# One kernel of four blocks on one core: in its second attention each engine gets its own order of work, and SyncE loads the next contexts

## The chip, the core and the metric

The kernel runs on one core of one Trainium2 chip. A core has five engines, each of which takes its instructions in order and waits for the others by semaphores: PE (TensorE, matmuls and transposes), DVE (VectorE), ACT (ScalarE), POOL (GpSimd) and SP (SyncE, which here only issues DMAs). The metric is the device time of one execution in microseconds (us). Three runs of the kernel before gave 686.07, 687.10 and 689.62 us; their median is 687.1.

## The reference, cut to what matters

```python
x = x + tanh(g_xattn[0]) * L0_xattn(layernorm(x), ctx, ctx, ...)      # first attention
x = x + tanh(g_ffn[0]) * L0_ffn(layernorm(x), ...)
x = x + tanh(g_xattn[1]) * L1_xattn(ctx, layernorm(x), ...)           # second attention
x = x + tanh(g_ffn[1]) * L1_ffn(layernorm(x), ...)

def L1_xattn(x, latents, gamma_x, beta_x, gamma_l, beta_l, Wq, Wkv, Wo):   # x is the context
    xn, ln = layer_norm(x, gamma_x, beta_x), layer_norm(latents, gamma_l, beta_l)
    q = heads(ln @ Wq) * 64 ** -0.5                 # 8 heads of 64
    k = concat(rope(heads(xn @ Wk)), heads(ln @ Wk))
    v = concat(heads(xn @ Wv), heads(ln @ Wv))
    return merge(softmax(q k^T) v) @ Wo
```

There are 8 batches, each with 56 queries and a context of 1500 rows of 128 numbers, all in float32.

## The kernel before

The first attention, the first feed-forward block and their set-up fill the first part of the time. The second attention works batch by batch, in two halves each, an early and a late one. What each does stands in one list of steps (EARLY, LATE); before the change PE, DVE and ACT all walk the same two lists and take from them what is theirs. POOL's order is written out in early_c and late_c of its own block. A step is named by a letter and numbers:

- X0 to X2: PE transposes a third of the next batch's normalised context into one of two ring banks (4 transposes); ACT copies it as float16 (x_hi), DVE makes the rest (x_lo).
- K00 to K32: PE computes the keys of one pair of heads (first number, 0 to 3) for a third of the context (second number), 3 matmuls, into a ring bank; DVE reads the bank twice (rotate_c): times the cosine into kr, times the sine into ux. After the third of a pair, SP swaps the halves of ux into us by four DMAs, and POOL adds us to kr (add_c). ux and us have two buffers, so the rotation of pair a waits for the add of pair a - 2: K20 (which is j == 0 of pair 2) waits for the add of pair 0. A ring bank is free again when the step two before it in the ring has been read.
- S0 to S3: PE computes scores, heads 0 to 3 (S0, S1) or 4 to 7 (S2, S3), against the first or second half of the keys, into one set of four banks, so that each waits for the exponentials of the last. DVE takes the maximum, ACT the exponentials (E0 to E3) with it. S0 and S1 need the adds of pairs 0 and 1, S2 and S3 those of pairs 2 and 3. S0 is taken for the next batch, at the end of the late half.
- T00 to T33: PE transposes a piece of the probabilities of E0 to E3 (first number) into one bank, and ACT copies it out, so that each turn waits for the last one's copy. T13 and T33 have two transposes, the others four.
- P0 to P12: PE sums probabilities times context, one chunk of 125 rows each, 12 the latents. The late half sums the batch's own heads 0 to 3 (h = 0), the early half heads 4 to 7 (h = 1) of the batch before.
- A0, A1 and POOL's below_c and weigh_c put the two halves of the keys together; R: PE spreads the resulting weights over a bank (scale_c), ACT copies it, DVE multiplies the sum with it (finish_c; F0, F1), POOL adds the two halves (merge_c).
- H0 to H5: ACT normalises two chunks each of the context of the batch after the next, in place. POOL multiplies by gamma (gamma_c) into xn, one of two buffers, which the P of the batch before last read, and adds beta (beta_c). Before the change gamma_c of the next batch stands at the end of the late half.

ACT issues the two DMAs that load the context of the batch after the next (load_c, line 1518), at the head of the late half, and H0 waits for them.

In the profile a group of instructions is named by its line: K is L1193, X L1184, S L1254 and L1261, T L1275, P L1289, R L1299 on PE; rotation L578, x_lo L567, maximum L587, finish L596 on DVE; exponentials L1469, turn's copy L1497, R's copy L1501, H L1398, A L1482 and L1485 on ACT; gamma L882, beta L888, add L894, merge L906, below L913, weigh L920 to L932 on POOL; the swaps L777 on SP.

Of the kernel before, what the change touches and what calls it, by code (L numbers as in the profile page):

```python
# [15 lines left out]
KP = 125  # L16
# [5 lines left out]
H0, G0 = 16, 4  # L22
# [43 lines left out]
EARLY = ["X0", "S1", "X1", "T00", "X2", "P0", "K00", "T01", "P1", "E1", "K01", "T02", "P2", "K02", "P3",  # L66
         "K10", "P4", "P5", "S2", "K11", "T10", "P6", "K12", "T11", "P7", "P8", "A0", "T12", "P9", "P10", "E2",
         "T13", "P11", "P12", "R"]
LATE = ["S3", "K20", "T20", "P0", "P1", "K21", "T21", "P2", "K22", "H0", "T22", "P3", "P4", "E3", "K30", "P5",
        "H1", "S0", "K31", "H2", "T30", "P6", "P7", "K32", "H3", "T31", "P8", "P9", "E0", "H4", "T32", "P10", "P11",  # L70
        "A1", "H5", "T33", "P12", "R"]
# [33 lines left out]
def build(nc, x, ctx_in, g_xattn, g_ffn, w0q, b0q, w0k, b0k, w0v, b0v, w0o, b0o, f0w1, f0b1, f0w2,  # L105
          f0b2, gam_x, bet_x, gam_l, bet_l, w1q, w1kv, w1o, f1w, f1b, tables, cos_t, sin_t, out):
    with ExitStack() as ctx:
# [255 lines left out]
        def _(dve):  # L363
# [276 lines left out]
            def early_c(b, left=True):  # L640

                n = b.next()
                if not b.first:
                    o = Batch(b.i - 1 + b.s, 1 - b.s)
                    finish_c(o, 0, turn_at(o, LATE, "R"))
                for what in EARLY:
                    if what[0] == "S":
# [6 lines left out]
            def late_c(b, left=2):  # L654

                n = b.next()
                for what in LATE:
# [8 lines left out]
            early_c(first)  # L666
            for n in range(B - 2):
                b = batch_c_of(n)
                late_c(b)
                early_c(b.next())  # L670
                finish_c(b, 1, turn_at(b.next(), EARLY, "R"))
            o, b = Batch(B // 2 - 1, 0), Batch(B // 2 - 1, 1)
            late_c(o, left=1)
            early_c(b, left=False)
            finish_c(o, 1, turn_at(b, EARLY, "R"))
            late_c(b, left=0)
# [32 lines left out]
        def _(sp):  # L709
# [96 lines left out]
        def _(pool):  # L806
# [109 lines left out]
            def weigh_c(b, g):  # L916
# [14 lines left out]
                pool.wait_ge(weight_step, n + 4)  # L931
                pool.tensor_tensor(wdiag[g][0:ROWS], sel[0:ROWS].unsqueeze(1).broadcast_to([ROWS, 4, 2 * Q]),  # L932
# [23 lines left out]
            def early_c(b):  # L956
                add_c(b, 2)
                add_c(b, 3)
                if not b.first:
                    merge_c(Batch(b.i - 1 + b.s, 1 - b.s), 0)  # L960
                below_c(b, 0)
                beta_c(b)
                weigh_c(b, 0)

            def late_c(b, left=True):
                n = b.next()
                if left:
                    add_c(n, 0)
                if not b.first:
                    merge_c(Batch(b.i - 1 + b.s, 1 - b.s), 1)  # L970
                if left:
                    add_c(n, 1)
                below_c(b, 1)
                if left:
                    gamma_c(n)
# [390 lines left out]
        def _(act):  # L1366
# [225 lines left out]
```

## Time and profile before

| | |
|---|---|
| Median of three runs | 687.1 us |
| The profiled execution: its time, its span | 690.46 us, 688.6 us |
| Busy in the span: PE, DVE, POOL, ACT | 568.4, 475.1, 367.1, 328.1 us |
| Second attention, steady halves | 386.9 to 623.4 us |
| Its last batch | 623.4 to 659.5 us |

The span is the time from the first instruction to the last. PE is the busiest engine over the whole. A share of busy time is a mean over stages; the rows below show single stages. In the tiles' names, arena is one large buffer that holds nearly all working data, and banks is all of PSUM.

### The profile page before, as it was taken

How to read it: one execution, taken by the hardware profiler on the slowest of the kernel's cores; microseconds unless marked ns; L12 is line 12 of the kernel's file. 1: busy time of each engine (PE TensorE's matmuls, PEld its weight loads, DVE VectorE, ACT ScalarE, POOL GpSimd, SP SyncE). 2: the span in 40 equal slices, each digit the busy share in tenths (PEclk: the TensorE clock that was granted, in tenths of full speed). 3: DMA queues.
4: the chain of work that ended last, by engine and by line, in shares of the span. 5: the costliest groups of instructions: out<-in, count | busy, mean ns of one | idle time of the engine just before them, and what ended most of it. 6: DMA issues, size and time to landing. Idle time of an engine off the chain costs nothing.

```text
span 688.6 us, 11070 instructions
## 1 busy us (share of the span) xinstructions
PE 568.4 (83%) x4189; PEld 346.2 (50%) x4189; DVE 475.1 (69%) x929; ACT 328.1 (48%) x646; POOL 367.1 (53%) x279
## 2 busy tenths in 40 slices
PE   4768999999999997863777898989889897998781
PEld 2326465555646553432344565655556555665551
DVE  2893889888888997866696475767667566763115
ACT  2414565555656556450145547563564646445400
POOL 4016655766565585413356565746767464677200
PEclk9967999999999999767799899999999999999995
DMA  4536413040321230012435153352515344131000
GB/s 123 128 89 85 120 44 93 21 114 23 91 64 50 69 90 1 11 80 46 103 88 138 45 135 91 81 126 63 135 46 135 90 102 122 47 90 46 1 0 13
DMA packets 22228, 52.29 MB, mean 76 GB/s; under 512 B 8150, under 2 KB 11926, under 8 KB 22112
## 3 DMA queue, kind: packets, MB, share of 16 engines
q1 hardware_dynamic: 18804, 46.72, 27.4%
q10 hardware_dynamic: 3372, 4.88, 2.6%
q8 instruction: 33, 0.54, 0.3%
q14 instruction: 19, 0.16, 0.1%
HBM read 16.55 MB, written 0.23 MB: 24 GB/s over the span
## 4 chain that ended last, share of the span: by engine, by line
PE 54%; DVE 15%; ACT 11%; DMA 7%; issue 7%; POOL 3%; ACTq 1%; SPq 0%; POOLq 0%; DVEq 0%
PE banks L1077 7%; PE banks L1193 6%; PE banks L1039 6%; PE banks L1254 6%; PE banks L1289 5%; ACT arena L1469 5%; PE banks L1061 4%; PE banks L1275 4%; DMA ctx_nat<-in_ctx 4%; DVE arena L426 4%; PE banks L1020 3%; PE banks L1023 3%; PE banks L1299 2%; DVE arena L587 2%; ACT ctx_nat L1398 2%
## 5 line engine op out<-in xcount | busy, mean ns | idle before, releaser
L426 DVE TENSOR_REDUCE arena<-banks 112x1 f32<-112x500 f32 x192 | 123.9, 674 | 31.6 <-PE banks L1039 30.7
L578 DVE SCALAR_TENSOR_TENSOR arena<-banks,arena 128x500 f32<-128x500 f32 x192 | 128.8, 731 | 11.4 <-PE banks L1193 7.5
L894 POOL TENSOR_TENSOR arena<-arena 128x1500 f32<-128x1500 f32 x32 | 98.9, 3102 | 41.8 <-DMA arena<-arena 41.6
L849 POOL TENSOR_TENSOR arena<-arena 125x896 f32<-125x896 f32 x48 | 100.2, 2087 | 37.2 <-ACT arena L1409 35.9
L1497 ACT ACTIVATE arena<-banks 125x448 f32<-125x448 f32 (+1 forms) x112 | 57.6, 514 | 102.9 <-PE banks L1275 102.8
L1289 PE MATMUL banks<-arena 125*128 125x224 f32 x384 | 93.6, 357 | 1.4 <-DVE arena L596 1.4
L1409 ACT ACTIVATE arena<-banks 125x896 f32<-125x896 f32 x96 | 87.8, 914 | 14.6 <-PE banks L1061 14.0
L587 DVE TENSOR_REDUCE arena<-banks 120x2 f32<-120x1500 f32 (+1 forms) x32 | 57.0, 1780 | 32.9 <-PE banks L1254 23.0
L1039 PE MATMUL banks<-arena 96*112 96x500 f16 x192 | 73.7, 415 | 5.6 <-DVE arena L426 5.3
L1275 PE MATMUL banks<-ident,arena 120*125 120x120 f32 (+1 forms) x416 | 66.6, 279 | 13.1 <-ACT arena L1497 11.8
L1275 PEld LDWEIGHTS banks<-ident,arena 120*125 120x125 f32 (+1 forms) x416 | 56.7, 183 | 33.3 <-ACT arena L1497 22.2
L1289 PEld LDWEIGHTS banks<-arena 125*128 125x128 f32 x384 | 65.8, 192 | 4.9 <-ACT tmp L1501 2.1
L1193 PE MATMUL banks<-arena,wk_hi 128*128 128x500 f16 x192 | 59.7, 394 | 7.7 <-DVE arena L567 5.9
L1254 PE MATMUL banks<-arena 64*56 64x375 f32 (+2 forms) x512 | 51.8, 522 | 16.2 <-ACT arena L1469 8.0
L838 POOL TENSOR_TENSOR arena<-ident_h,arena 112x448 f16<-112x448 f16 x32 | 29.9, 934 | 62.8 <-DVE arena L439 62.8
L1469 ACT ACTIVATE arena<-banks,arena 120x750 f32<-120x750 f32 (+1 forms) x64 | 57.4, 907 | 12.0 <-DVE arena L587 12.0
L1077 PE MATMUL banks<-arena 125*32 125x224 f32 x768 | 57.8, 371 | 1.1 <-ACT arena L1409 0.8
L920 POOL TENSOR_TENSOR arena<-arena 120x4 f32<-120x4 f32 x16 | 3.3, 204 | 98.5 <-ACT arena L1485 98.5
L1061 PE MATMUL banks<-arena 128*125 128x224 f16 x384 | 55.3, 268 | 0.4 <-ACT arena L1385 0.4
L1061 PEld LDWEIGHTS banks<-arena 128*125 128x125 f16 x384 | 44.6, 140 | 14.2 <-issue 5.9
L1039 PEld LDWEIGHTS banks<-arena 96*112 96x112 f16 x192 | 24.6, 132 | 45.6 <-DVE arena L426 27.0
L1398 ACT ACTIVATE ctx_nat<-ctx_nat,arena 125x128 f32<-125x128 f32 x96 | 41.3, 486 | 3.9 <-DMA ctx_nat<-in_ctx 3.7
(181 smaller groups left out, 837.9 us busy)
## 6 DMA issues: line engine op xcount, KB each, us to landing
arena<-arena SPq DMA_DIRECT2D x128, 187.5 KB, 3.4
arena<-arena SPq DMA_DIRECT2D x96, 93.8 KB, 2.2
ctx_nat<-in_ctx ACTq DMA_DIRECT2D x6, 672.0 KB
ctx_nat<-in_ctx SPq DMA_DIRECT2D x5, 750.0 KB
arena<-in_ctx SPq DMA_DIRECT2D x2, 750.0 KB
ctx_nat<-in_ctx SPq DMA_DIRECT2D x2, 672.0 KB
ctx_nat<-in_ctx SPq DMA_DIRECT2D x3, 250.0 KB
arena<-arena SPq DMA_DIRECT2D x2, 375.0 KB, 9.9
```

The source lines that it names most:

```text
L426: dve.tensor_reduce(max3[0:112, k // 3, k % 3:k % 3 + 1], bank[0:112, 0:NB], AX.X, ALU.max)\
L578: ins = dve.scalar_tensor_tensor(out=to, in0=bank, scalar=kb[:, a:a + 1], in1=table_j[:, cols_j], op0=ALU.add, op1=ALU.mult)
L849: pool.tensor_tensor(psum[0:KP], pt[0][0:KP] if k == 1 else psum[0:KP], pt[c % RING_P][0:KP], ALU.add).then_inc(pooled, 1)
L894: pool.tensor_tensor(kr[b.s][:, a, 0:S], kr[b.s][:, a, 0:S], us[a % 2], ALU.add)\
L1039: pe.matmul(banks_of[k % len(banks_of)][0:112, 0:NB], qb[b.s][0:96, g, m * 112:(m + 1) * 112], ks[b.s][0:96, g, j * NB:(j + 1) * NB], star ...
L1061: mm = pe.matmul(st_bank[c % 2][0:KP, g // 2, (g % 2) * GQ:(g % 2 + 1) * GQ], ks[b.s][:, g, c * KP:(c + 1) * KP], qb[b.s][:, g, :], start= ...
L1077: mm = pe.matmul(acc[32 * g:32 * g + 32, min(w, 1) * GQ:(min(w, 1) + 1) * GQ], ones[0:KP, 0:32] if w else val[b.s][0:KP, c, 32 * g:32 * g ...
L1193: mm = pe.matmul(bank[:, 0:NB], w[:, cols_a], v[:, j * NB:(j + 1) * NB], start=(n == 0), stop=(n == 2))
L1254: mm = pe.matmul(score4[64 * c:64 * c + Q, 2 * r + k, 0:keys], q1[rows, a, b.n * Q:(b.n + 1) * Q], kr[b.s][rows, a, start:start + keys], s ...
L1275: mm = pe.transpose(misc[0:n, k * ROWS:(k + 1) * ROWS], prob[u % 2][0:ROWS, r, at:at + n], ident[0:ROWS, 0:ROWS])
L1289: mm = pe.matmul(acc[:, half * QUAD:(half + 1) * QUAD], xn[b.s][0:KP, c, :] if c < NC else lat_nat[0:Q, b.n, :], prob_t[0:KP, h, c, :] if ...
L1469: ins = act.activation(prob[u % 2][0:ROWS, r, 0:2 * w].rearrange("p (k w) -> p k w", k=2), score4[0:ROWS, 2 * r:2 * r + 2, 0:w], ACT.Exp, ...
```

## The change

PE keeps the lists EARLY and LATE, in a new order; ACT and DVE get lists of their own. POOL's halves are written in a new order, and two of its steps get a wait more: gamma_c, of the batch before last's P (pvc_done), and the last product of weigh_c (of R's copy). The loads of the next contexts go from ACT's queue to SP's, where they stand ahead of a batch's swaps.

```diff
-EARLY = ["X0", "S1", "X1", "T00", "X2", "P0", "K00", "T01", "P1", "E1", "K01", "T02", "P2", "K02", "P3",
...
+EARLY = ["X0", "X1", "S1", "T00", "P0", "X2", "P1", "T01", "P2", "P3", "K00", "P4", "K01", "T02", "P5", "P6",
+         "K02", "T10", "P7", "K10", "T11", "S2", "T12", "P8", "P9", "P10", "T13", "K11", "K12", "P11", "R",
+         "P12"]
-LATE = ["S3", "K20", "T20", "P0", "P1", "K21", "T21", "P2", "K22", "H0", "T22", "P3", "P4", "E3", "K30", "P5",
...
+LATE = ["S3", "T20", "P0", "K20", "T21", "K21", "P1", "P2", "T22", "P3", "K22", "P4", "K30", "T30", "P5",
+        "P6", "P7", "T31", "S0", "T32", "P8", "K31", "T33", "P9", "P10", "K32", "P11", "R", "P12"]
+ACT_EARLY = ["X0", "X1", "T00", "X2", "T01", "E1", "T02", "T10", "A0", "T11", "T12", "T13", "E2", "R"]
+ACT_LATE = ["H0", "H1", "T20", "H2", "T21", "E3", "T22", "A1", "T30", "H3", "T31", "H4", "T32", "H5", "T33",
+            "E0", "R"]
+DVE_EARLY = ["F0", "X0", "X1", "S1", "X2", "K00", "K01", "K02", "K10", "S2", "K11", "K12", "F1"]
+DVE_LATE = ["S3", "K20", "K21", "K22", "K30", "S0", "K31", "K32"]
...
+            def load_c(b):
+                sp.wait_ge(gam_done, b.n - 1)
+                for p in (slice(0, 112), slice(112, KP)):
+                    sp.dma_start(ctx_nat[b.s][p], ctx_dram[b.n][p]).then_inc(ctx_c[b.s], SEG)
+
             for n in range(1, B):
+                if n + 1 < B:
+                    load_c(batch_c_of(n + 1))
...
             def gamma_c(b):
                 pool.wait_ge(xhat_done, b.n + 1)
+                if b.n >= 2:
+                    pool.wait_ge(pvc_done, 2 * (b.n - 1))
...
+                if not b.first:
+
+                    p = Batch(b.i - 1 + b.s, 1 - b.s)
+                    pool.wait_ge(t_free, turn_at(b, EARLY, "R") + 1 if g else turn_at(p, LATE, "R") + 1)
...
             def early_c(b):
+                o = Batch(b.i - 1 + b.s, 1 - b.s)
+                beta_c(b)
                 add_c(b, 2)
+                if not b.first:
+                    merge_c(o, 0)
                 add_c(b, 3)
-                if not b.first:
-                    merge_c(Batch(b.i - 1 + b.s, 1 - b.s), 0)
                 below_c(b, 0)
-                beta_c(b)
                 weigh_c(b, 0)
 
             def late_c(b, left=True):
-                n = b.next()
+                n, o = b.next(), Batch(b.i - 1 + b.s, 1 - b.s)
+                if left:
+                    gamma_c(n)
                 if left:
                     add_c(n, 0)
-                if not b.first:
-                    merge_c(Batch(b.i - 1 + b.s, 1 - b.s), 1)
+                below_c(b, 1)
                 if left:
                     add_c(n, 1)
-                below_c(b, 1)
-                if left:
-                    gamma_c(n)
+                if not b.first:
+                    merge_c(o, 1)
                 weigh_c(b, 1)
...
-            def load_c(b):
-                act.wait_ge(gam_done, b.n - 1)
-                for p in (slice(0, 112), slice(112, KP)):
-                    act.dma_start(ctx_nat[b.s][p], ctx_dram[b.n][p]).then_inc(ctx_c[b.s], SEG)
-
             def half_c(b, slots, left=2):
 
                 o = Batch(b.i - 1 + b.s, 1 - b.s)
                 h = 1 if slots is EARLY else 0
-                if left == 2 and not h:
-                    load_c(b.next(2))
-                for what in slots:
+                for what in ACT_EARLY if h else ACT_LATE:
```

No instruction of an engine is added or taken away, apart from the waits. DVE's order changes in one place: x_lo of X1 comes ahead of the maximum S1.

POOL (GpSimd), the late half of batch 6, up to the first step of its weighing, with the semaphores waited for. L894 is the add, of pair 0 and then 1, L906 merge, L913 below, L882 gamma, L920 the first step of weighing. Before:

```order
L894 TENSOR_TENSOR arena<-arena 128x1500 [waits us_in0]
L906 TENSOR_TENSOR arena<-arena 128x2x2x56 [waits pxa_done]
L894 TENSOR_TENSOR arena<-arena 128x1500 [waits us_in1]
L913 TENSOR_TENSOR arena<-arena 120x2 [waits away_done,smax_done]
L882 TENSOR_TENSOR arena<-ctx_nat,rows 125x1536 [waits xhat_done]
L920 TENSOR_TENSOR arena<-arena 120x4 [waits away_done,exp1_done]
```

After (L892 is gamma, L904 the add, L923 below, L916 merge, L930 the weighing):

```order
L892 TENSOR_TENSOR arena<-ctx_nat,rows 125x1536 [waits pvc_done,xhat_done]
L904 TENSOR_TENSOR arena<-arena 128x1500 [waits us_in0]
L923 TENSOR_TENSOR arena<-arena 120x2 [waits away_done,smax_done]
L904 TENSOR_TENSOR arena<-arena 128x1500 [waits us_in1]
L916 TENSOR_TENSOR arena<-arena 128x2x2x56 [waits pxa_done]
L930 TENSOR_TENSOR arena<-arena 120x4 [waits away_done,exp1_done]
```

Gamma has come from the last place but one to the head, with a wait for pvc_done; the two adds stand behind it.

ACT (ScalarE), the second part of the late half of batch 5, from T30's copy to R's. L1497 copies a turn, L1469 is an exponential (x2: one pair), L1398 normalises, L1482 and L1485 are A1, L1501 copies R. Before:

```order
L1497 ACTIVATE arena<-banks 125x448
L1398 ACTIVATE ctx_nat<-ctx_nat,arena 125x128 x2
L1497 ACTIVATE arena<-banks 125x448
L1469 ACTIVATE arena<-banks,arena 120x750 x2
L1398 ACTIVATE ctx_nat<-ctx_nat,arena 125x128 x2
L1497 ACTIVATE arena<-banks 125x448
L1482 ACTIVATE arena<-arena 120x2 x2
L1485 ACTIVATE arena<-arena 120x4
L1398 ACTIVATE ctx_nat<-ctx_nat,arena 125x128 x2
L1497 ACTIVATE arena<-banks 56x224
L1501 ACTIVATE tmp<-banks 128x448
```

After, from the same copy (L1512 copies a turn, L1413 normalises, L1484 is the exponential, L1516 copies R):

```order
L1512 ACTIVATE arena<-banks 125x448
L1413 ACTIVATE ctx_nat<-ctx_nat,arena 125x128 x2
L1512 ACTIVATE arena<-banks 125x448
L1413 ACTIVATE ctx_nat<-ctx_nat,arena 125x128 x2
L1512 ACTIVATE arena<-banks 125x448
L1413 ACTIVATE ctx_nat<-ctx_nat,arena 125x128 x2
L1512 ACTIVATE arena<-banks 56x224
L1484 ACTIVATE arena<-banks,arena 120x750 x2
L1516 ACTIVATE tmp<-banks 128x448
```

E0's exponentials have come from between the copies of T31 and T32 to behind the last turn's; A1 has gone further up, out of the rows.

PE (TensorE), the end of an early half, from T12 to the first scores of the late half. L1275 is a turn, L1289 a P (x2: two of them; with raw: P12), L1299 R, L1254 the scores. Before:

```order
L1275 MATMUL banks<-ident,arena 125x120 x4
L1289 MATMUL banks<-arena 128x224 x2
L1275 MATMUL banks<-ident,arena 56x120 x2
L1289 MATMUL banks<-arena 128x224
L1289 MATMUL banks<-arena,raw 128x224
L1299 MATMUL banks<-arena,ones 128x448
L1254 MATMUL banks<-arena 56x403 x4
L1254 MATMUL banks<-arena 56x347 x4
L1261 MATMUL banks<-arena 56x56 x4
```

After (L1290 is a turn, L1304 a P, L1208 a K, L1314 R, L1269 the scores):

```order
L1290 MATMUL banks<-ident,arena 125x120 x4
L1304 MATMUL banks<-arena 128x224 x3
L1290 MATMUL banks<-ident,arena 56x120 x2
L1208 MATMUL banks<-arena,wk_hi 128x500 x2
L1208 MATMUL banks<-arena,wk_lo 128x500
L1208 MATMUL banks<-arena,wk_hi 128x500 x2
L1208 MATMUL banks<-arena,wk_lo 128x500
L1304 MATMUL banks<-arena 128x224
L1314 MATMUL banks<-arena,ones 128x448
L1304 MATMUL banks<-arena,raw 128x224
L1269 MATMUL banks<-arena 56x403 x4
L1269 MATMUL banks<-arena 56x347 x4
```

Two K have come in between T13 and R, and P12 has gone behind R, to the last place of the half.

## Rows read from the trace of the kernel before

**Rows 1.** Busy by stages: span, PE, PEld, DVE, ACT, POOL (x count), clock, DMA share, GB/s.

```profile
386.91:623.39 236.48, 210.14 (x1416) 137.34 (x1417) 157.49 (x198) 128.44 (x306) 150.32 (x120) 0.97 0.38 93
427.14:446.23 19.09, 17.61 (x124) 11.81 (x125) 14.18 (x18) 9.59 (x22) 14.79 (x14) 1.00 0.27 62
465.37:486.10 20.73, 19.23 (x124) 12.40 (x125) 14.24 (x18) 9.70 (x22) 13.72 (x14) 0.92 0.25 57
623.39:651.81 28.42, 24.94 (x173) 16.78 (x173) 6.65 (x5) 14.26 (x34) 15.13 (x18) 1.00 0.07 18
```

**Rows 2.** Timeline of PE, its rows with a wait (start, us, work, [idle before <-releaser]).

```profile
496.06 1.49 PE L1254 MATMUL banks<-arena 64*56 64x375 f32 x16 [1.18 <-ACT arena L1469]
...
504.11 0.39 PE L1275 MATMUL banks<-ident,arena 120*56 120x120 f32 x2 [1.47 <-ACT arena L1497]
...
505.63 0.99 PE L1299 MATMUL banks<-nrm_t,ones 120*128 120x448 f32 x2 [0.56 <-ACT arena L1497]
...
511.18 0.59 PE L1193 MATMUL banks<-arena,wk_hi 128*128 128x500 f16 x2 [0.79 <-DVE arena L567]
```

**Rows 3.** Timeline of ACT in the same late half.

```profile
501.03 0.88 ACT L1469 ACTIVATE arena<-banks,arena 120x750 f32<-120x750 f32 x1
...
502.75 0.88 ACT L1398 ACTIVATE ctx_nat<-ctx_nat,arena 125x128 f32<-125x128 f32 x2
503.52 0.54 ACT L1497 ACTIVATE arena<-banks 125x448 f32<-125x448 f32 x1
```

**Rows 4.** Timeline of PE, start to start, where nothing waits.

```profile
477.97 1.49 PE L1254 MATMUL banks<-arena 64*56 64x375 f32 x16
479.39 0.59 PE L1193 MATMUL banks<-arena,wk_hi 128*128 128x500 f16 x2
...
480.46 0.55 PE L1289 MATMUL banks<-arena 125*128 125x224 f32 x2
480.86 0.58 PE L1193 MATMUL banks<-arena,wk_hi 128*128 128x500 f16 x2
...
481.49 0.59 PE L1275 MATMUL banks<-ident,arena 120*125 120x120 f32 x4
481.92 0.93 PE L1289 MATMUL banks<-arena 125*128 125x224 f32 x4
...
486.10 0.99 PE L1299 MATMUL banks<-arena,ones 120*128 120x448 f32 x2 [0.70 <-ACT arena L1497]
487.02 1.48 PE L1254 MATMUL banks<-arena 64*56 64x403 f32 x16
...
488.54 0.60 PE L1193 MATMUL banks<-arena,wk_hi 128*128 128x500 f16 x2
```

**Rows 5.** Timeline of POOL: an add (even batch), gamma, an add (odd batch).

```profile
485.75 3.36 POOL L894 TENSOR_TENSOR arena<-arena 128x1500 f32<-128x1500 f32 x1
...
493.59 3.44 POOL L882 TENSOR_TENSOR arena<-ctx_nat,rows 125x1536 f32<-125x1536 f32 x1
...
605.27 2.84 POOL L894 TENSOR_TENSOR arena<-arena 128x1500 f32<-128x1500 f32 x1
```

**Rows 6.** Timeline of DVE: the maximum S3, then K20 to K22.

```profile
488.68 1.84 DVE L587 TENSOR_REDUCE arena<-banks 120x2 f32<-120x1612 f32 x1 [0.34 <-PE banks L1261]
490.43 3.96 DVE L578 SCALAR_TENSOR_TENSOR arena<-banks,arena 128x500 f32<-128x500 f32 x6
```

**Rows 7.** The line of SP's swap DMAs: each issue, and to landing.

```profile
L777 SPq DMA_DIRECT2D arena<-arena x128: 507/592/1821, 310.0 to 622.9; - x128
...
DMA to landing us min/median/max: 2.5/3.4/7.4
```

**Rows 8.** Timeline of PE, batch 0: S2, then S3, then S0 of batch 1.

```profile
357.65 1.49 PE L1254 MATMUL banks<-arena 64*56 64x375 f32 x16 [0.82 <-POOL arena L894]
...
365.43 1.49 PE L1254 MATMUL banks<-arena 64*56 64x403 f32 x16 [1.44 <-ACT arena L1469]
...
375.69 1.49 PE L1254 MATMUL banks<-arena 64*56 64x375 f32 x16 [2.41 <-POOL arena L894]
```

More of the change, by code:

```diff
@@ L60 @@
 PIECES = 2 * G0 * NJ
-EARLY = ["X0", "S1", "X1", "T00", "X2", "P0", "K00", "T01", "P1", "E1", "K01", "T02", "P2", "K02", "P3",
-         "K10", "P4", "P5", "S2", "K11", "T10", "P6", "K12", "T11", "P7", "P8", "A0", "T12", "P9", "P10", "E2",
-         "T13", "P11", "P12", "R"]
-LATE = ["S3", "K20", "T20", "P0", "P1", "K21", "T21", "P2", "K22", "H0", "T22", "P3", "P4", "E3", "K30", "P5",
-        "H1", "S0", "K31", "H2", "T30", "P6", "P7", "K32", "H3", "T31", "P8", "P9", "E0", "H4", "T32", "P10", "P11",
-        "A1", "H5", "T33", "P12", "R"]
+EARLY = ["X0", "X1", "S1", "T00", "P0", "X2", "P1", "T01", "P2", "P3", "K00", "P4", "K01", "T02", "P5", "P6",
[8 more added lines that the diff above has]
+DVE_LATE = ["S3", "K20", "K21", "K22", "K30", "S0", "K31", "K32"]
 HK = S // 2
@@ L640, in early_c @@
             def early_c(b, left=True):
-                n = b.next()
-                if not b.first:
[L644 to L647, printed above, removed]
+                n, o = b.next(), Batch(b.i - 1 + b.s, 1 - b.s)
+                for what in DVE_EARLY:
+                    if what == "F0":
+                        if not b.first:
+                            finish_c(o, 0, turn_at(o, LATE, "R"))
+                    elif what == "F1":
+                        if not b.first:
+                            finish_c(o, 1, turn_at(b, EARLY, "R"))
+                    elif what[0] == "S":
                         max_c(b, int(what[1]))
@@ L652, in early_c, with late_c @@
                         rotate_c(n, int(what[1]), int(what[2]))
-            def late_c(b, left=2):
+            def late_c(b, left=True):
                 n = b.next()
-                for what in LATE:
+                for what in DVE_LATE:
                     if what == "S0":
@@ L664, in late_c @@
                         rotate_c(n, int(what[1]), int(what[2]))
[L666 to L676, printed above, removed]
+            for n in range(B):
+                early_c(batch_c_of(n), left=n < B - 1)
+                late_c(batch_c_of(n), left=n < B - 1)
+            b = batch_c_of(B - 1)
             finish_c(b, 0, turn_at(b, LATE, "R"))
@@ L956, in early_c @@
             def early_c(b):
+                o = Batch(b.i - 1 + b.s, 1 - b.s)
+                beta_c(b)
                 add_c(b, 2)
+                if not b.first:
+                    merge_c(o, 0)
                 add_c(b, 3)
-                if not b.first:
-                    merge_c(Batch(b.i - 1 + b.s, 1 - b.s), 0)
                 below_c(b, 0)
-                beta_c(b)
                 weigh_c(b, 0)
             def late_c(b, left=True):
-                n = b.next()
+                n, o = b.next(), Batch(b.i - 1 + b.s, 1 - b.s)
+                if left:
+                    gamma_c(n)
                 if left:
                     add_c(n, 0)
-                if not b.first:
-                    merge_c(Batch(b.i - 1 + b.s, 1 - b.s), 1)
+                below_c(b, 1)
                 if left:
                     add_c(n, 1)
-                below_c(b, 1)
-                if left:
-                    gamma_c(n)
+                if not b.first:
+                    merge_c(o, 1)
                 weigh_c(b, 1)
```

## The prediction

> **What bounds the kernel now.** I first read the stages with their busy times. From the scale matmul R of batch 0's late half to that of batch 6's, twelve half batches take 236.5 us, with TensorE (PE) busy for 210.1 of them, VectorE (DVE) 157.5, GpSimd (POOL) 150.3 and ScalarE (ACT) 128.4 [rows 1]. So PE bounds the second attention, and all there is to win is its waits. Next come PE's waits, in order of time, in one late half, which ends with R at 505.6. S0 waits 1.2 us for the exponentials E3, T33 waits 1.5 us, and R 0.6 us for T33's copy [rows 2]. Why T33 waits stands on ACT: E0 (1.7 us) and two chunks of normalising (H) stand ahead of the copy of T32 [rows 3]. The early half loses 0.8 us where the first K waits for DVE's x_lo behind the maximum S1 [rows 2], and 0.7 at its R, at 486.1 [rows 4]. Last the clock: one early half took 19.09 us at a granted clock of 1.00, another 20.73 at 0.92 [rows 1]. Part of the latter ran at 1.2 GHz instead of 2.4, after a late half with the waits above. Such a fall costs 1.64 us.
>
> **What PE needs without waits.** Start to start [rows 4]: an even S 1.42 us, an odd S 1.52, a K 0.63, a turn T 0.43 (an X, four transposes too, the same), a P 0.40, R 0.92; a half turn (T13, T33) I take as 0.22. An early half is 3 X, S1, S2, 6 and a half turns, 6 K, 13 P and R: 1.3 + 2.9 + 2.8 + 3.8 + 5.2 + 0.9 = 16.9 us. A late half lacks the X: 15.6. Today's average is 19.7.
>
> **The new orders, edit by edit.** I put the new rows end to end with these durations and asked at each row whether what it waits for is there. DVE needs 1.75 us for a maximum and 3.96/3 = 1.32 for the rotation of one K [rows 6]; a turn's copy on ACT 0.54, an exponential pair 1.72 [rows 3].
>
> *Early half, t = 0 at X0.* S1 now starts at 0.9 instead of between X0 and X1, and its maximum comes on DVE after the x_lo of X0 and X1, from 2.7 to 4.5. K00 stands at 5.4 and finds its x_lo: the 0.8 us are gone. E1 runs 5.1 to 6.9, ahead of T10 at 8.8. Turns are spaced 1.4 us or more; one and its copy take 0.59 + 0.54 = 1.1 [rows 3, 4]. S2 at 10.7 needs add 3 of the batch. K32 was rotated at about 0; its swap is four DMAs, issued 0.59 apart, that land 3.4 us after issue [rows 7], so at 5.2, and the add takes up to 3.36 [rows 5]: 8.5, in time. T13's copy, then E2, end at 16.0, and S3 follows at 16.9: 0.7 us to spare, the thinnest place. R now comes behind K11, K12 and P11, long after T13's copy, so its wait goes. The early half comes to **16.9 us**.
>
> *Late half, t = 0 at S3.* On ACT, E0 moves behind T33 and each H stands between turns, so the waits of T33, R and (E3 now right behind T21, S0 at 9 us) of S0 go. But POOL's gamma moves from the end of the half to its head, with a new wait: its buffer xn must have been read by all P of the batch before, and the last of these, P12, is now the very last row of the early half, behind R. So gamma cannot start before t = 0.2 and ends at 3.65 (3.44 us); the add of pair 0 stands behind it and ends at 6.5 or 7.0 (2.84 us where the batch is odd, 3.36 where even) [rows 5]. DVE may not rotate K20 before that add, as both use one buffer (ux): K20 is rotated at 7.85 or 8.4. PE's K22 takes K20's bank and would stand at 5.7: **a new wait of 2.2 to 2.7 us**, and K30 then waits another 0.3 for K21's rotation. Behind PE in this wait are T30, S0 and everything else of the half. In the kernel before, the add stood at the head of the late half and gamma behind it, off the path. Add 1 follows at 7.2 to 10.5 and S0, now at about 12.4, finds it. The late half comes to 15.6 + 2.45 + 0.3 = **18.4 us**.
>
> *The loads.* Two DMAs on ACT's queue become two on SP's, behind the last swap (a = 3) and half a batch ahead of the first H. Nothing waits for them there; ahead of the next swap SP has some 10 us. I cost this at nothing; the cover is that add 3 may land 2 us later (S2 at 10.7 against 8.5) before PE feels it. By the longest landing, 7.4 us [rows 7], the swap would land at 9.2 and S2 start 1.9 us late. By the median it costs 0, which I take, as the load's packets come behind the swap's. The Trainium skill (DMA: Bandwidth & Descriptors, Issuing engines are not separate DMA queues) says SP and ACT feed the same DMA engines, so the new queue by itself would gain no bandwidth; no row here tells more, and by it the sum is the same.
>
> *The new wait of wdiag* (R copied) ends 10 us before it is asked for: nothing.
>
> *The clock.* A wait of 2.5 us on PE in every late half is longer than any single one of today's, and today 4 of 6 such halves were followed by a fall. I take 5 falls of 1.64 us = 8.2, from between 0 and 6 (9.8).
>
> The Trainium skill (TensorE: Matmul & The Clock Gate, HAM oscillation) shows a clock that falls after long waits for DMA; read as "short waits leave it alone", it would have 0 falls here and the time 8 us lower. The trace has falls after waits of 1.5 and 0.6 us, so I do not follow it, but it is a rival below.
>
> **The sum.** Twelve halves: 6 x (16.9 + 18.4) + 8.2 = 220.0, against 236.5: −16.5. The start: S2 of batch 0 stays at 357.65 (it waits for add 3). Its maximum and E2 end at 362.6, where S3 can start, 2.8 us earlier than 365.43; then S0's wait of 2.4 us for add 1, the fall behind it and the three waits of the late half go, since batch 1's gamma has no P to wait for and only about 0.3 is left [rows 8]: R at 377.3 instead of 386.9, of which I count −9.5. The end: batch 7 has no K, and from R to R it took 28.4 us [rows 1]. I get 12.4 + 12.65 = 25.0, −3.4 (S2 waits for add 3 at 7.1, then S3 for E2). The rest is the same instructions. Together −29.4. The profiled execution took 690.5 us (span 688.6): 661 for one like it. The median is 687.1, 0.5% lower: **658 us**.
>
> **The rivals.**
> 1. *No fall of the clock*: all else as above, 650. For it: between the gaps PE is now busy without a break. Against: four falls today with smaller gaps.
> 2. *No gamma wait*: 35.3 us a batch become 32.5, also no falls: 658 − 6 x 2.75 − 8.2 = 633. It needs gamma to be ready before P12, against the wait in the code.
> 3. *Half of the gain*: waits that I call covered are not. The chain S, maximum, E, next S has 0.7 us to spare at S3, and add 3 covers 2 us. Each microsecond lost per batch costs 7; one to two and a half give 665 to 676. For it: the bounds above; it is what a walk by medians misses.
> 4. *No change*: 3 to 4.5 us per batch come back as waits, 684 to 690.
> 5. *Slower*: the load now shares the engines with swap 3 in each early half. Add 3 is late; below, A0 and T11 queue behind it on POOL and ACT, and S2 on PE. It costs 1 us per us past a landing of 7.2, in seven halves. To lose 29.4 + 3.4 us it must land 4.7 us later, at 11.9 after the rotation. The longest landing gives 9.2, so this would need contention that no row has: 692.
>
> **How the numbers follow.** Forecast 0.58 (own range 653 to 664), rival 1 0.12, rival 2 0.04, rival 3 0.17, rival 4 0.04, rival 5 0.05. From 649 to 675 lies what leaves out less than 2 in 10. About 0.5% (3.4 us) is what a measurement can tell from no change; faster by more 0.91, within 0.04, slower 0.05.
>
> **What would show it.** R to R 16.9 in early halves (15 to 17 if POOL's start moves), 18.4 in late ones, 20.0 with a fall. PE's largest wait is in the late half, ahead of K22, for DVE's rotation; DVE's in turn for POOL's add; POOL's gamma starts at P12's end. No wait of T33 for ACT, no wait of ACT's H for the DMA. It is wrong if gamma starts earlier, if S2 or S3 waits over 0.5 us, if the swap lands over 7 us after its rotation, or if the clock stays at 1.00 from 380 us on.

## The result and the profile after

The changed kernel took 667.1 us (median of 4 runs, 665.84 to 669.74) against 686.6 for the one before: a ratio of 0.971, with a 95% interval of 0.967 to 0.975, or 19.5 us less. Forecast were 658 us, with a range of 649 to 675 and one of 653 to 664 for the forecast itself. The profiled execution took 665.84 us, its span 664.0.

The page of the kernel after: busy time by engine, the chain that ended last by engine, and two groups (busy, mean ns of one | idle before, and what ended it).

```profile
PE 561.1 (85%) x4189; PEld 351.5 (53%) x4189; DVE 475.9 (72%) x929; ACT 330.9 (50%) x646; POOL 367.6 (55%) x279
...
PE 64%; DVE 14%; issue 8%; POOL 5%; ACT 4%; DMA 2%; ACTq 1%; SPq 1%; POOLq 0%; DVEq 0%
...
L892 POOL TENSOR_TENSOR arena<-ctx_nat,rows 125x1536 f32<-125x1536 f32 x8 | 27.6, 3444 | 25.7 <-PE banks L1304 25.6
L1413 ACT ACTIVATE ctx_nat<-ctx_nat,arena 125x128 f32<-125x128 f32 x96 | 41.2, 483 | 0.0
```

PE is busy for 85% of the span instead of 83%. Of the chain that ended last, PE now has 64% instead of 54, and ACT 4% instead of 11. Gamma (L892) waits 25.6 us for PE's P (L1304), which it never did before; the chunks of normalising (L1413) wait for nothing any more.

The stages after, in the columns of [rows 1]: the twelve halves, an early half, a late half, a piece of that late half, and the last batch.

```profile
core 0: us, PE busy (x) PEld busy (x) DVE busy (x) ACT busy (x) POOL busy (x), PEclk, DMA share, GB/s
376.24:599.30 223.06, 208.83 (x1417) 144.50 (x1416) 158.68 (x199) 131.42 (x307) 154.61 (x122) 0.96 0.41 101
412.41:429.71 17.30, 17.30 (x126) 12.29 (x125) 13.67 (x18) 9.90 (x23) 9.62 (x9) 1.00 0.55 134
466.76:487.03 20.27, 17.70 (x113) 11.92 (x113) 12.87 (x17) 12.76 (x32) 18.32 (x12) 0.92 0.32 77
478.00:480.00 2.00, 2.00 (x8) 1.39 (x8) 1.66 (x3) 0.00 (x0) 1.84 (x5) 0.50 0.00 0
599.30:627.44 28.14, 24.58 (x173) 17.47 (x173) 7.85 (x7) 14.65 (x36) 9.13 (x16) 1.00 0.12 28
```

Against [rows 1], the twelve halves fell from 236.5 to 223.1 us, the early half to 17.3 with PE busy in all of it, and the last batch from 28.4 only to 28.1. R of batch 0's late half stands at 376.2 instead of 386.9; 1.6 of these 10.7 us come from stages ahead of the change, where X0 of the first early half starts at 346.06 instead of 347.64. No part of the change lies there. From 200 to 300 us the granted clock was 0.92 in the trace before and 0.97 in this one, and in the twelve traces of this case that X0 starts anywhere from 345.6 to 349.7. From the last R but one to the end of the span it is 36.6 instead of 36.8. So the traces differ by 1.6 + 9.1 + 13.4 + 0.3 + 0.2 = 24.6 us.

From R to R, the early halves take 17.29 or 17.30 us, all six. The late ones take 18.88, 19.76, 20.27, 19.98, 20.38 and 20.03. In each of the last five a piece runs at a granted clock of 0.50 (1.2 GHz), as 478 to 480 shows above. Next is the timeline of PE in the late half from 466.8 to 487.0, to be held against [rows 2]:

```profile
468.18 1.48 PE L1269 MATMUL banks<-arena 64*56 64x403 f32 x16
...
473.51 0.55 PE L1304 MATMUL banks<-arena 125*128 125x224 f32 x2
476.63 0.59 PE L1208 MATMUL banks<-arena,wk_hi 128*128 128x500 f16 x2 [2.57 <-DVE arena L583]
...
482.06 1.49 PE L1269 MATMUL banks<-arena 64*56 64x375 f32 x16
...
485.04 0.37 PE L1290 MATMUL banks<-ident,arena 120*56 120x120 f32 x2
...
487.03 0.92 PE L1314 MATMUL banks<-nrm_t,ones 120*128 120x448 f32 x2
```

T33 (485.04), S0 (482.06) and R (487.03) wait for nothing; all three did before. In their place stands one wait of 2.57 us ahead of K22, for DVE's rotation (L583). In every second late half, where the add takes 2.84 us instead of 3.36, it is half a microsecond shorter:

```profile
439.07 0.59 PE L1208 MATMUL banks<-arena,wk_hi 128*128 128x500 f16 x2 [2.06 <-DVE arena L583]
```

So three late halves have a wait of 2.57 us and three one of 2.06. What DVE waited for in the half shown, and POOL's rows behind that:

```profile
475.19 3.97 DVE L583 SCALAR_TENSOR_TENSOR arena<-banks,arena 128x500 f32<-128x500 f32 x6 [3.52 <-POOL arena L904]
```

```profile
468.40 3.45 POOL L892 TENSOR_TENSOR arena<-ctx_nat,rows 125x1536 f32<-125x1536 f32 x1 [4.26 <-PE banks L1304]
471.81 3.35 POOL L904 TENSOR_TENSOR arena<-arena 128x1500 f32<-128x1500 f32 x1
475.12 0.19 POOL L923 TENSOR_TENSOR arena<-arena 120x2 f32<-120x2 f32 x1
475.27 3.35 POOL L904 TENSOR_TENSOR arena<-arena 128x1500 f32<-128x1500 f32 x1
```

Gamma (468.40) starts when P12 (467.61, 0.64 us) has ended, after a wait of 4.26 us. The add of pair 0 ends at 475.16, DVE starts to rotate K20 at 475.19, and K22 can take its bank 1.4 us later. An early half, on PE:

```profile
493.91 0.59 PE L1208 MATMUL banks<-arena,wk_hi 128*128 128x500 f16 x2
...
499.37 1.49 PE L1269 MATMUL banks<-arena 64*56 64x375 f32 x16
500.79 0.69 PE L1290 MATMUL banks<-ident,arena 120*125 120x120 f32 x4
...
504.33 0.92 PE L1314 MATMUL banks<-arena,ones 120*128 120x448 f32 x2
505.17 0.64 PE L1304 MATMUL banks<-arena,raw 56*128 56x224 f32 x2
505.75 0.56 PE L1269 MATMUL banks<-arena 64*56 64x403 f32 x4
```

K00 (493.91) and R (504.33) have lost their waits of 0.8 and 0.7 us. A turn behind a score costs more than I took (500.79 to the next P 0.53 us, not 0.43), and so do R and P12 together (504.33 to 505.75: 1.42, not 1.32).

### The profile page after: what moved, and what is told of

Read it like the earlier page. It is cut to its first block, busy times and chain, and to the rows that moved or that the text cites. A ratio compares the mean times of both kernels' runs of the same rounds, so it can differ in the third digit from the quotient of the medians.

```text
span 664.0 us, 11090 instructions
## 1 busy us (share of the span) xinstructions
PE 561.1 (85%) x4189; PEld 351.5 (53%) x4189; DVE 475.9 (72%) x929; ACT 330.9 (50%) x646; POOL 367.6 (55%) x279
## 4 chain that ended last, share of the span: by engine, by line
PE 64%; DVE 14%; issue 8%; POOL 5%; ACT 4%; DMA 2%; ACTq 1%; SPq 1%; POOLq 0%; DVEq 0%
PE banks L1304 10%; PE banks L1208 8%; PE banks L1092 7%; PE banks L1054 7%; PE banks L1290 6%; PE banks L1269 6%; PE banks L1076 4%; PE banks L1035 3%; POOL arena L904 3%; PE banks L1038 3%; DVE arena L431 3%; DVE arena L583 3%; PE banks L1314 2%; DMA arena<-in_L_xattn_bq 2%; PE banks L1199 2%
## 5 line engine op out<-in xcount | busy, mean ns | idle before, releaser
L583 DVE SCALAR_TENSOR_TENSOR arena<-banks,arena 128x500 f32<-128x500 f32 x192 | 129.4, 731 | 39.4 <-POOL arena L904 21.6
L904 POOL TENSOR_TENSOR arena<-arena 128x1500 f32<-128x1500 f32 x32 | 99.3, 3103 | 61.4 <-DMA arena<-arena 61.4
L1512 ACT ACTIVATE arena<-banks 125x448 f32<-125x448 f32 (+1 forms) x112 | 57.9, 517 | 97.5 <-PE banks L1290 95.7
L1304 PE MATMUL banks<-arena 125*128 125x224 f32 x384 | 96.2, 365 | 0.9 <-DVE arena L601 0.9
L1208 PE MATMUL banks<-arena,wk_hi 128*128 128x500 f16 x192 | 61.2, 402 | 15.9 <-DVE arena L583 15.5
L1290 PEld LDWEIGHTS banks<-ident,arena 120*125 120x125 f32 (+1 forms) x416 | 59.2, 188 | 25.1 <-issue 9.5
L1304 PEld LDWEIGHTS banks<-arena 125*128 125x128 f32 x384 | 69.1, 198 | 6.3 <-ACT tmp L1516 1.2
L1290 PE MATMUL banks<-ident,arena 120*125 120x120 f32 (+1 forms) x416 | 69.2, 287 | 3.7 <-ACT arena L1512 3.7
L1484 ACT ACTIVATE arena<-banks,arena 120x750 f32<-120x750 f32 (+1 forms) x64 | 57.2, 902 | 12.3 <-DVE arena L592 12.3
L1269 PE MATMUL banks<-arena 64*56 64x375 f32 (+2 forms) x512 | 48.8, 497 | 6.3 <-issue 4.8
L892 POOL TENSOR_TENSOR arena<-ctx_nat,rows 125x1536 f32<-125x1536 f32 x8 | 27.6, 3444 | 25.7 <-PE banks L1304 25.6
L1413 ACT ACTIVATE ctx_nat<-ctx_nat,arena 125x128 f32<-125x128 f32 x96 | 41.2, 483 | 0.0
```

The lines of the kernel that those rows point to most:

```text
L583: ins = dve.scalar_tensor_tensor(out=to, in0=bank, scalar=kb[:, a:a + 1], in1=table_j[:, cols_j], op0=ALU.add, op1=ALU.mult)
L904: pool.tensor_tensor(kr[b.s][:, a, 0:S], kr[b.s][:, a, 0:S], us[a % 2], ALU.add)\
L1208: mm = pe.matmul(bank[:, 0:NB], w[:, cols_a], v[:, j * NB:(j + 1) * NB], start=(n == 0), stop=(n == 2))
L1269: mm = pe.matmul(score4[64 * c:64 * c + Q, 2 * r + k, 0:keys], q1[rows, a, b.n * Q:(b.n + 1) * Q], kr[b.s][rows, a, start:start + keys], s ...
L1290: mm = pe.transpose(misc[0:n, k * ROWS:(k + 1) * ROWS], prob[u % 2][0:ROWS, r, at:at + n], ident[0:ROWS, 0:ROWS])
L1304: mm = pe.matmul(acc[:, half * QUAD:(half + 1) * QUAD], xn[b.s][0:KP, c, :] if c < NC else lat_nat[0:Q, b.n, :], prob_t[0:KP, h, c, :] if ...
```

## The experiments

Each changes one thing in the changed kernel, where nothing else is said. "Halves" are the twelve from R to R, 223.1 us in the changed kernel. The ratios are to the kernel before, whose medians beside the experiments were 685.4 to 687.5 us. The changed kernel was timed only for the result above, so a difference to its 667.1 is uncertain by another microsecond or two.

**P12 ahead of R.** Does the wait of K22 hang on the last P?

```diff
-"T13", "K11", "K12", "P11", "R", "P12"]
+"T13", "K11", "K12", "P11", "P12", "R"]
```

> The changed kernel with P12 ahead of R, instead of behind it, at the end of the early half on TensorE. Theory 1 (TensorE's wait ahead of K22 hangs on the last P, through gamma, the add of pair 0 and the rotation of K20): gamma starts about 0.9 us earlier, the wait ahead of K22 falls from 2.6 to about 1.7 us, and the late halves lose 0.9 us each: 5 to 6 us less than the changed kernel's 667, and up to 8 more if the granted clock then no longer falls in them. Theory 2 (K20's rotation waits for something else, as the landing of pair 0's swap, and gamma only stands beside it): no change within 1 us.

Measured: 654.4 us (0.952 of the kernel before, 0.948 to 0.957), 12.7 less than the changed kernel. K22 and its late half:

```profile
475.92 0.59 PE L1208 MATMUL banks<-arena,wk_hi 128*128 128x500 f16 x2 [1.63 <-DVE arena L583]
```

```profile
467.45:484.92 17.47, 15.73 (x111) 10.71 (x111) 12.11 (x16) 12.01 (x30) 16.93 (x12) 1.00 0.37 88
```

The wait is 1.63 instead of 2.57 us, and in the next batch, where the add takes 2.84 us, 1.11 instead of 2.06. The halves take 211.0 us: a batch is 0.75 us shorter than one of the changed kernel without a fall, and the clock does not fall once between 348 and 640 us. This gives the price of the falls: late halves without one differ by 0.52 us between even and odd batches here, so that of the changed kernel, 18.88 with an even one, would take 18.6 on average; its six took 119.3 in all, hence 7.6 us for five falls.

**Gamma behind the add of pair 0 and below.**

```diff
 def late_c(b, left=True):
-    gamma_c(n)
     add_c(n, 0)
     below_c(b, 1)
+    gamma_c(n)
     add_c(n, 1)
```

> The changed kernel with gamma moved on GpSimd from the head of the late half to behind the add of pair 0 and below, where it has to wait for the swap of pair 1 anyway; nothing else moves. Theory 1 (gamma at the head is the cause): the wait ahead of K22 goes. Next is S0, for the add of pair 1, as that swap lands about 6.3 us after K12's rotation and gamma ends at 7: a wait of about 1 us. Late halves 17.0 instead of 18.5 us without falls of the clock, 9 us less, and most of the 8.5 us of the five falls go too: 650 to 658 us. Theory 2 (another wait of the same size stands behind gamma): within 2 us of 667, with the wait at another row.

Measured: 646.7 us (0.942; 0.938 to 0.946), 20.4 less than the changed kernel. POOL in one late half, and PE's largest wait in it:

```profile
464.43 3.38 POOL L904 TENSOR_TENSOR arena<-arena 128x1500 f32<-128x1500 f32 x1 [3.69 <-DMA arena<-arena]
...
468.35 0.20 POOL L923 TENSOR_TENSOR arena<-arena 120x2 f32<-120x2 f32 x1 [0.55 <-DVE arena L592]
468.50 3.45 POOL L892 TENSOR_TENSOR arena<-ctx_nat,rows 125x1536 f32<-125x1536 f32 x1
471.90 3.37 POOL L904 TENSOR_TENSOR arena<-arena 128x1500 f32<-128x1500 f32 x1
```

```profile
475.32 1.49 PE L1269 MATMUL banks<-arena 64*56 64x375 f32 x16 [1.00 <-POOL arena L904]
```

K22 no longer waits. S0 waits 1.0 us (0.5 in the next batch) for the add of pair 1, which waits for gamma, and gamma 0.55 us for below's maximum. The late halves take 16.4 and 16.9 us, a little less than the 17.0 expected, and no fall is left; so the time comes out 3 us below the expected range. So gamma at the head of the half, and nothing behind it, held K22.

**Gamma between the add of pair 0 and below.** It starts from the kernel just told.

```diff
     add_c(n, 0)
-    below_c(b, 1)
     gamma_c(n)
+    below_c(b, 1)
```

> The kernel with gamma behind the add of pair 0, but now ahead of below instead of behind it. Theory 1 (the wait of S0 of 0.5 to 1.0 us in that kernel comes from gamma's start, which below holds up by 0.55 us until the maximum S3): gamma and the add of pair 1 come 0.5 us earlier, late halves 16.4 to 16.9 become 16.1 to 16.5, 2 to 3 us less than 646.7. Theory 2 (the landing of pair 1's swap sets S0): no change within 0.5 us.

Measured: 641.7 us (0.9345; 0.931 to 0.938), the lowest of all, 25.4 less than the changed kernel. POOL in one late half, and PE's scores S0 in it:

```profile
460.11 3.37 POOL L904 TENSOR_TENSOR arena<-arena 128x1500 f32<-128x1500 f32 x1 [3.52 <-DMA arena<-arena]
463.42 3.45 POOL L892 TENSOR_TENSOR arena<-ctx_nat,rows 125x1536 f32<-125x1536 f32 x1
466.83 0.20 POOL L923 TENSOR_TENSOR arena<-arena 120x2 f32<-120x2 f32 x1
466.98 3.37 POOL L904 TENSOR_TENSOR arena<-arena 128x1500 f32<-128x1500 f32 x1
```

```profile
470.41 1.49 PE L1269 MATMUL banks<-arena 64*56 64x375 f32 x16 [0.22 <-POOL arena L904]
```

The add now follows gamma at once, S0 waits 0.2 us or not at all, and the late halves take 15.9 us, 0.5 to 1.0 less than in the last kernel: about twice what I expected (5 us in all against 2 to 3). PE's rows alone account for nearly all of the period: 17.3 + 15.9.

**The same with P12 ahead of R.**

```diff
-"T13", "K11", "K12", "P11", "R", "P12"]
+"T13", "K11", "K12", "P11", "P12", "R"]
```

> The kernel with gamma between the add of pair 0 and below, and P12 also ahead of R. Theory 1 (with gamma off the head of the late half nothing waits for the last P any more, so P12's place is free): within 1 us of 641.7, the early halves 0.6 us longer and the late ones as much shorter. Theory 2 (P12 ahead of R is worth 0.7 us a batch by itself, as in the kernel where gamma stood at the head): 637.

Measured: 643.5 us (0.936; 0.932 to 0.939). That is 1.8 us more than 641.7, but the two ratios, 0.936 and 0.9345, differ by less than their intervals. Theory 2 falls: where gamma is off the head, P12's place gains nothing. In the traces a batch takes 33.35 us against 33.16 with the same rows; early halves take 17.96, late ones 15.4.

**ScalarE on its old order.**

```diff
-ACT_LATE = ["H0", "H1", "T20", "H2", "T21", "E3", "T22", "A1", "T30", "H3", "T31", "H4", "T32", "H5", "T33",
-            "E0", "R"]
+ACT_LATE = ["T20", "T21", "H0", "T22", "E3", "H1", "H2", "T30", "H3", "T31", "E0", "H4", "T32", "A1", "H5",
+            "T33", "R"]
```

The early half's T11, A0 and E2, T13 were turned back likewise.

> The changed kernel with ScalarE on its old order of steps (E0 between T31 and T32, the chunks of H between as before), the loads still on SyncE. Theory 1: with S0 later than before, E0 holds up the copy of T32 by about 3 us, T33 waits for it in each late half, and R by 0.6 us for T13's copy in each early one: 3 to 4 us a batch, 20 to 28 in all: 687 to 695, no better than before the change. Theory 2 (ScalarE has room, and its order matters little beside GpSimd's chain): within 3 us of 667.

Measured: 708.4 us (1.031; 1.027 to 1.035), 41 more than the changed kernel and slower than the one before.

```profile
462.26 0.60 PE L1290 MATMUL banks<-ident,arena 120*56 120x120 f32 x2 [3.27 <-ACT arena L1512]
```

T33 waits 3.27 us for ACT, as expected, and the early half's R 0.4; the wait ahead of K22 stays as it was. The halves take 256.5 us, 33.4 more. Six times 3.7 us of waits are 22 of them. The rest is the clock: it now falls in every late half, in three of them twice, and three of the falls last twice as long. The direction was right, but the 20 to 28 us expected were half to two thirds of what came.

**TensorE on its old lists.**

```diff
-EARLY = ["X0", "X1", "S1", "T00", "P0", "X2", "P1", "T01", "P2", "P3", "K00", "P4", "K01", "T02", "P5", "P6",
-         "K02", "T10", "P7", "K10", "T11", "S2", "T12", "P8", "P9", "P10", "T13", "K11", "K12", "P11", "R",
-         "P12"]
+EARLY = ["X0", "S1", "X1", "T00", "X2", "P0", "K00", "T01", "P1", "E1", "K01", "T02", "P2", "K02", "P3",
+         "K10", "P4", "P5", "S2", "K11", "T10", "P6", "K12", "T11", "P7", "P8", "A0", "T12", "P9", "P10", "E2",
+         "T13", "P11", "P12", "R"]
...
```

LATE was turned back likewise; the lists of ScalarE and VectorE stayed the new ones.

> The changed kernel with TensorE alone on its old lists of steps; all other engines as changed. Theory 1 (TensorE's new order is what takes away the waits of the early half): the early halves get back a wait of about 0.8 us ahead of K00 and one at R, 18.5 to 19 instead of 17.3 us. In the late halves P12 stands ahead of R, so that the wait for gamma's chain is 0.9 us shorter, but R waits for T33's copy again. In all plus 4 to 10 us if the clock does not fall, 671 to 677. Theory 2 (the orders of ScalarE and GpSimd brought it all): within 2 us of 667.

Measured: 679.3 us (0.988; 0.983 to 0.993), 12 more than the changed kernel.

```profile
466.29 0.60 PE L1209 MATMUL banks<-arena,wk_hi 128*128 128x500 f16 x2 [0.30 <-DVE arena L573]
468.68 0.59 PE L1209 MATMUL banks<-arena,wk_hi 128*128 128x500 f16 x2 [0.77 <-DVE arena L573]
...
488.57 0.60 PE L1209 MATMUL banks<-arena,wk_hi 128*128 128x500 f16 x2 [2.10 <-DVE arena L584]
```

The early half waits again, 0.3 + 0.8 us where DVE's x_lo are late, and takes 19.3 us. K22's wait is 1.6 to 2.1 us in the late ones. The waits at R that I expected did not come; S1 and S3 wait 0.3 us each for ScalarE instead. The time is a little above what I had written, 671 to 677, though the clock falls in only two of six late halves. TensorE's order is worth a part of the gain.

**GpSimd on its old order, in both halves.**

```diff
             def early_c(b):
-                beta_c(b)
                 add_c(b, 2)
-                if not b.first:
-                    merge_c(o, 0)
                 add_c(b, 3)
+                if not b.first:
+                    merge_c(Batch(b.i - 1 + b.s, 1 - b.s), 0)
                 below_c(b, 0)
+                beta_c(b)
                 weigh_c(b, 0)
             def late_c(b, left=True):
-                if left:
-                    gamma_c(n)
                 if left:
                     add_c(n, 0)
-                below_c(b, 1)
+                if not b.first:
+                    merge_c(Batch(b.i - 1 + b.s, 1 - b.s), 1)
                 if left:
                     add_c(n, 1)
-                if not b.first:
-                    merge_c(o, 1)
+                below_c(b, 1)
+                if left:
+                    gamma_c(n)
                 weigh_c(b, 1)
```

> The changed kernel with GpSimd on its old order in both halves (gamma at the end, but below behind the add of pair 1; the waits that the change added are kept). Theory 1 (GpSimd's new order cost time): the wait ahead of K22 goes, but below comes only at 10.4 us of the late half, and ScalarE, which has A1 ahead of T30's copy, stands until then: TensorE waits 2 to 3 us at T31 instead. 655 to 667. Theory 2 (GpSimd's new order is part of the gain): slower than 667 by over 2 us.

Measured: 652.6 us (0.950; 0.946 to 0.954), 14.5 less than the changed kernel. PE waits at a turn for ACT, which has A1 ahead of the copy:

```profile
476.45 0.69 PE L1289 MATMUL banks<-ident,arena 120*125 120x120 f32 x4 [1.34 <-ACT arena L1511]
```

It waits 0.8 to 1.5 us, not 2 to 3, and the clock does not fall in the twelve halves, so that the time comes out 2.4 us below the expected range. So of the three new orders, that of GpSimd as written was a loss beside the others.

**The loads back on ScalarE**, at the head of the late half, with all new orders.

```diff
+                if left == 2 and not h:
+                    load_c(b.next(2))
                 for what in ACT_EARLY if h else ACT_LATE:
```

> The changed kernel with the context loads issued by ScalarE at the head of the late half, as before the change, while ScalarE's order has H0 and H1 ahead of T20. Theory 1 (the loads' place half a batch ahead is what lets H stand there): H0 waits about 5 us for its load, T20's copy comes at 6 to 7 us instead of 2.3, TensorE waits at T21 some 4 us, of which the wait at K22 takes back 2.4: late halves 2 to 4 us longer, 12 to 20 us in all: 679 to 687 us. Theory 2 (a load costs nothing where it stands, since the transfers are short): within 1 us of 667.

Measured: 683.9 us (0.994; 0.991 to 0.997), 16.8 more than the changed kernel. Two lines of its waits from 380 to 590 us (engine, line waited for: us in total, times, longest):

```profile
ACT ctx_nat L1411 <- DMA ctx_nat<-in_ctx: 27.1, 5, 6.0
PE banks L1288 <- ACT arena L1510: 22.0, 5, 5.0
```

H (L1411) waits up to 6.0 us for its load, and behind it PE 3.8 to 5 us for T20's copy; the wait ahead of K22 is gone in these halves. They take 21.3 to 23.7 us, where four of the five falls last twice as long as in the changed kernel. The last late half, which has no H, takes 18.4.

**The loads alone**, in the kernel before.

```diff
+            def load_c(b):
+                sp.wait_ge(gam_done, b.n - 1)
+                for p in (slice(0, 112), slice(112, KP)):
+                    sp.dma_start(ctx_nat[b.s][p], ctx_dram[b.n][p]).then_inc(ctx_c[b.s], SEG)
+
             for n in range(1, B):
+                if n + 1 < B:
+                    load_c(batch_c_of(n + 1))
                 for a in range(NP1):
                     swap_halves(batch_c_of(n), a)
...
-                if left == 2 and not h:
-                    load_c(b.next(2))
```

> The kernel before with only the loads moved to SyncE, half a batch ahead; all orders as before. Theory 1 (the loads matter only for the order that they allow on ScalarE): H0's wait of 0.6 to 1.1 us for the load goes, but it stands ahead of T22's copy and E3, not of the copy that T33 waits for, so that at most E3 and with it S0 come up to 1 us earlier in a late half: 0 to 5 us less than 686, about -2. Theory 2 (the early loads by themselves are a good part of the gain of 19.5 us): 5 to 10 us less.

Measured: 683.2 us, a ratio of 0.993 (0.991 to 0.996), 4.3 less in its own comparison. Five late halves take 19.12 us instead of 19.1 to 19.9 (the last takes 17.8 in both), about 2 us less in all. In this trace the clock falls after two of the late halves instead of four, which is another 3.3 us. Alone the loads are worth little; they are what lets H stand at the head of ScalarE's half.

**The kernel before, profiled again.**

> The kernel before, unchanged, for a second profile. If the gap between the traces (24.6 us) and between the medians (19.5) comes from where the clock fell in that one profiled execution, the number or the place of the falls will differ from the first profile by 2 or more, in stages that the change doesn't touch too, and the halves without a fall will have the same lengths within 0.1 us (19.1 and 19.5).

It took 690.0 us, like the first profile (690.46), above the median of 17 runs in that comparison, 686.6 (684.45 to 693.36). The twelve halves took 237.0 us with four falls after the first R, in the same early halves as before, and the early halves 19.09 or 20.7 again. So in these two executions the stages of the second attention repeat within 1 us, which speaks against the theory that the first profile had falls there by chance. Both profiles of this kernel lie 3.5 us above its median, and the one of the changed kernel 1.3 below; that is the difference between 24.6 us in the traces and 19.5 in the medians. The clock goes with it: of the 41 executions of the kernel before beside the experiments, the four shortest (684.1 to 684.5 us) had a mean granted clock of 0.941 to 0.951, the four longest (692.3 to 693.4) one of 0.930 to 0.936. The profiled execution of the changed kernel had the highest of its four, 0.939 against 0.929 to 0.934. In which stage the shorter executions of the kernel before gain stays open: none of them was traced.

## Why the prediction was right, and what it missed

The time lay in the range of 649 to 675, and the late half's mechanism, the chain from P12 through gamma, the add and the rotation to K22, came as worked out. But the gain was two thirds of the 29 us forecast, and 667.1 lies outside the 653 to 664 that the forecast gave for itself, where rival 3 had put its 665 to 676. Rival 3's reason did not come: no score waited in the steady halves. What missed are terms of the sum and the step from profile to median.

- *The early half*: forecast 16.9, measured 17.29 us, without a wait. The term was too small by 0.39, six times (2.3 us), in part because I priced the turns behind a score (0.1 each) and P12 behind R (0.1) like any other.
- *The late half*: forecast 18.4, measured 18.6 on average without falls. Two small misses partly cancel: the wait ahead of K22 was 2.31 us on average instead of 2.45, and the rows themselves take more than the 15.6 us priced, as the kernel with gamma between the add and below shows (15.9 us, with hardly a wait). K30's 0.3 came as 0.25. Counted from S3 (468.18), gamma, the add, K20's rotation and K22 were forecast at 0.2, 3.65, 7.0 and 8.4 us for this parity; the rows above have them at 0.22, 3.63, 7.01 and 8.45. That this chain is the cause is shown by the two experiments that broke it, P12 moved and gamma moved.
- *The falls*: five forecast, five measured, 7.6 us against 8.2. That it was five is in part luck: the prediction chose the number between 0 and 6, because it took waits of 2.5 us in every late half to be longer than any of the kernel before. But three of the five falls came behind waits of 2.06 us, shorter than the 2.41 that stands in the trace before. The first wait of 2.57 us had no fall behind it. With waits of 1.6 us or less (P12 ahead of R) there were none.
- *The swap's landing*, forecast at 5.2 us after the rotation, is a missed step. The rotation of K32 ends at 413.61 and 488.23 in two batches with a load behind the swap, and at 600.51 in the last, which has none:

```profile
419.11 3.38 POOL L904 TENSOR_TENSOR arena<-arena 128x1500 f32<-128x1500 f32 x1 [2.87 <-DMA arena<-arena]
...
494.66 3.38 POOL L904 TENSOR_TENSOR arena<-arena 128x1500 f32<-128x1500 f32 x1 [4.68 <-DMA arena<-arena]
...
606.70 2.84 POOL L904 TENSOR_TENSOR arena<-arena 128x1500 f32<-128x1500 f32 x1 [4.45 <-DMA arena<-arena]
```

The adds start as the swap lands, 5.5, 6.4 and 6.2 us after. With a load behind it the swap landed after 5.5 to 5.6 us in four batches and 6.4 in one, without a load after 6.0 and 6.2, so no cost of the load shows, and rival 5 falls. The sum of issue times and the median landing was 0.3 to 1.2 us short. In the steady halves S2 had this to spare.

- *The end* failed: −3.4 forecast, −0.3 measured. The early half took 14.30 us against 12.4, and the late one 13.84 against 12.65. PE in the last batch:

```profile
607.25 0.67 PE L1290 MATMUL banks<-ident,arena 120*125 120x120 f32 x4 [0.64 <-ACT arena L1512]
...
609.59 1.49 PE L1269 MATMUL banks<-arena 64*56 64x375 f32 x16 [0.35 <-POOL arena L904]
...
621.85 0.67 PE L1290 MATMUL banks<-ident,arena 120*125 120x120 f32 x4 [0.89 <-ACT arena L1512]
...
624.73 0.69 PE L1290 MATMUL banks<-ident,arena 120*125 120x120 f32 x4 [0.64 <-ACT arena L1512]
```

In the early half the term that failed is the start of S2, forecast at 7.1 us. Counted from S1 (600.72), it came at 8.9, when the add of pair 3 ended (606.70 + 2.84 = 609.54). The late landing of the swap is 1.0 us of this; how the prediction came to 7.1 it doesn't say. T10 (607.25), which I had wait for E1 alone, also waits 0.64 us for T02's copy behind E1, but that costs nothing here, as PE would have waited for the add anyway.

In the late half no term stood for the copies. T30 (621.85) waits 0.89 us for T22's copy, which now stands behind E3 on ACT. T32 (624.73) waits 0.64 us for T31's copy, because S0, which fills the place between these turns, is missing in the last batch. ScalarE's order alone does not cost this: with TensorE's lists turned back and ScalarE's kept, the same half took 12.78 us, less than the 13.16 of the kernel before. In the steady halves K and S0 fill this time, so there the orders cost nothing.

- *The start*: −9.5 forecast, −10.7 measured, 1.6 of it ahead of the stages that changed, so −9.1 by the change.
- *Loads and wdiag at nothing*: right. No H waits for a DMA, and no weighing for R's copy.

Of the 9 us between 658 and 667, 3.1 lie in the halves and 3.1 in the end, less 1.2 and 0.2 at the start and behind: 4.8, so that an execution like the profiled one was forecast at 661 and took 665.8. The other 4.3 come from how profile and median stand to each other: the prediction took 3 us off for the kernel before, whose profiled execution lies above its median, but that of the changed kernel lies 1.3 us below.

The Trainium skill (TensorE: Matmul & The Clock Gate, HAM oscillation) has the falls behind long waits for DMA. Here, without any wait of PE for a DMA, one wait of 2.05 to 2.57 us in each late half of the changed kernel was followed by a fall in five of six, and one of 1.63 or 1.1 us in none. In the kernel before, waits of 0.6 to 1.6 us close together were followed by a fall in four of six.

## What to carry to other kernels

When every engine gets its own order, check each buffer wait against the last reader on the other engine: a step moved to the head of a half waits for whatever now stands last in the half before. Walk the links with durations from the trace, and count an engine's copy behind a long instruction as a link too. Where a filler disappears (the last batch), the same order can cost. A wait on TensorE costs more than its length when the clock falls behind it, so take away the longest first: 0.9 us less of one wait gave 2.1 us per batch here, some 1.3 of it from the falls.

## What the runs showed of the hardware

The same add on GpSimd takes 3.36 us in even batches and 2.84 in odd ones in each trace. The two use different buffers for the keys (kr); whether the place of the buffer is the reason no run shows. One wait of 2.57 or 2.06 us on TensorE in each late half was followed by a granted clock of 0.50 in five of six, one of 1.63 or 1.1 us in none. Such a fall cost 1.5 to 1.6 us.
